# One stage for an attention's output and the next layer's projection, and two aggregation walks written out without loops

## The chip, the cores and the metric

The program runs on one core of a Trainium2 chip. The metric is the device time of one execution in microseconds (us), the median of several runs. The engines are TensorE (PE in the profile; its weight loads are PEld), VectorE (DVE), ScalarE (ACT), GpSimd (POOL) and SyncE (SP). Each has an instruction queue of its own, executed in order; they meet only at semaphores. SyncE and GpSimd also issue the DMA transfers spoken of here.

## The reference, cut to what matters

A graph of 3125 nodes with 256 features and 50,000 edges sorted by destination passes through four layers, each followed by a normalisation of rows. Layers 0 and 1 sum neighbours' rows (the aggregations). Layer 2 is two attentions in a row and a small network:

```python
def _ga_layer(h, src, dst, Wq, Wk, Wv, Wo, g, b):
    q = (h @ Wq).reshape(n, H, DK)
    k = (h @ Wk).reshape(n, H, DK)
    v = (h @ Wv).reshape(n, H, DV)
    e = jnp.sum(q[dst] * k[src], axis=-1) / np.sqrt(DK)
    ...
    agg = jax.ops.segment_sum(msg, dst, num_segments=n).reshape(n, H * DV)
    out = agg @ Wo
    return _layer_norm(out + h, g, b)
for l in range(Wq.shape[0]):
    h = _ga_layer(h, src, dst, Wq[l], Wk[l], Wv[l], Wo[l], ln_g[l], ln_b[l])
```

So the second attention's q, k and v are products of the first one's normalised output, row by row.

## The kernel before, in words

Nodes stand in `NB` = 25 blocks of 128 rows, edges in `K` = 416 pairs of an edge tile and a node block, walked in `NBATCH` = 52 batches of `G` = 8. The program is a sequence of stages. Each stage is one `Block` with a queue per engine, and a stage ends with a barrier of all engines and the clearing of its semaphores. The order is: tables, `aggregate` (first), `dense0`, `aggregate` (second), `dense1`, then for each of the two layers `project`, `attend`, `after_attention`, and last `mlp` and the stages of layer 3.

**`aggregate`.** GpSimd gathers 128 rows for each pair with an indirect DMA (L686), up to four batches ahead. This walk is a Python loop, so it is written out in the program. ScalarE makes one-hots of the destinations (L751, L755). TensorE multiplies each gathered tile with its one-hot (L724, L726, L728) and also counts edges between nodes with 8-bit products (L709). VectorE adds each product into `t.acc` (L823), makes one-hots of the sources for the next batch (L800 and five times L804, a `tensor_scalar` over 1600 16-bit elements), and merges counts (L814). SyncE stores a row of counts per batch (L860). The queues of TensorE, ScalarE, VectorE and SyncE are made by `over_batches`: the first four batches are written out, then a hardware loop takes four batches per turn, with register arithmetic for addresses and semaphore targets. For ScalarE and VectorE the last four batches are written out again (`last=True`). `each_batch`, which the attentions use, writes all 52 out:

```python
def each_batch(eng, step, lag=0):

    for i in range(NBATCH + lag):
        step(i, i % SLOTS)
```

**`project(layer)`**, one step per block: VectorE copies the block of `t.x` (L1284), TensorE turns it by two transposes (L933), ScalarE copies that out of its bank (L1330), TensorE multiplies with Wq (L1311), Wk and Wv (L1317). VectorE keeps the query (L1289), ScalarE copies k and v into a ring of two (L1336, L1337), SyncE stores them in DRAM for the gathers of the attention (L1346). GpSimd clears the whole accumulator `t.acc` at the start (L1295).

**`after_attention(layer)`**, a pipeline of five steps per block: VectorE divides the accumulated sums by the sum of weights (`total` L1892, `share` L1901, mean L1907), TensorE turns the block (L933) and multiplies it with Wo (L1939), ScalarE copying in between (L1952). Three steps later VectorE adds the residual (L1896) and takes the statistics (L903, L910). Then ScalarE takes the square root (L915), VectorE its reciprocal (L920), normalises (L926) and applies gain and offset (L1919, L1921) into `t.x`. Both stages wait for all their weights first (`load`, L879), and both walk the blocks by `over_bins`: six written out, a loop of two per turn, the rest written out.

`two_back(eng, signal, b)` waits until the block two back has released a buffer. All fp32 products appear in the trace as several passes.

Of the kernel before, what the change touches and what calls it, by code (L numbers as in the profile page):

```python
# [5 lines left out]
F32 = mybir.dt.float32  # L6
# [4 lines left out]
ALU = mybir.AluOpType  # L11
# [3 lines left out]
P = 128  # L15
N = 3125
E = 50000
D = 256
H, DK = 8, 32
HZ = DK + 1  # L20
W = H * HZ
# [36 lines left out]
def over_batches(eng, step, lag=0, last=False):  # L58

    for i in range(SLOTS):
        step(i, i)
    rounds = NBATCH // SLOTS - last
    with eng.Fori(1, rounds) as n:
        for slot in range(SLOTS):
            step(n * SLOTS + slot, slot)
    for i in range(rounds * SLOTS, NBATCH + lag):
# [7 lines that stand above are left out]
# [555 lines left out]
def aggregate(nc, t, d, phase, table, width, ones_column, first_group):  # L631
# [8 lines left out]
    with ExitStack() as ctx:  # L640
# [50 lines left out]
        def _(pe):  # L691
# [21 lines left out]
            def step(i, slot):  # L713
                pe.wait_ge(gathered[slot], (i - slot) * (16 * G // SLOTS) + 16 * G)
                for j in range(G):
# [16 lines left out]
                    if j == G - 2:  # L732
                        pe.wait_ge(added, k)
                        count(i, slot, SHARED)
                        count(i, slot, 5)
            over_batches(pe, step)

        @block.scalar
        def _(act):
            if first_group == 0:  # L740
                act.wait_ge(primed, len(ON_ACT))
                act.sem_inc(carried, len(ON_ACT))
            else:
                for n, c in enumerate(ON_ACT):
                    act.wait_ge(primed, n + 1)
                    act.activation(counts(c), t.row_counts[:, 1, edges(c)], ACT.Copy,
                                   scale=t.keep[:, first_group:first_group + 1]).then_inc(carried, 1)

            def find_onehots(k, half):
                for j in range(HG):  # L750
                    act.activation(onehot[:, half, j, :], t.node[:, :], ACT.Abs, scale=-1.0,  # L751
                                   bias=t.dst_at[:, bass.ds(k + j, 1)]).then_inc(distance_ready, 1)
                act.wait_ge(distance_ready, k + HG)
                four = onehot[:, half, :, :]
                act.activation(four, four, ACT.Relu, scale=-1.0, bias=1.0).then_inc(onehot_ready, 1)  # L755

            def keep_counts(i, slot, c):
                n = ON_ACT.index(c)
                act.wait_ge(chunk_done, i * NC + IN_TURN.index(c) + 1)
                if n == 0 and (in_loop(i) or i >= 2):  # L760
                    act.wait_ge(stored, (i - 1) * 16)
                    act.sem_inc(row_taken, 1)
                act.copy(t.row_counts[:, slot % 2, edges(c)], counts(c)).then_inc(copied, 1)  # L763
                act.wait_ge(copied, i * len(ON_ACT) + n + 1)
                act.sem_inc(copy_waited, 1)
                act.activation(counts(c), counts(c), ACT.Copy,  # L766
                               scale=t.keep[:, bass.ds(i + first_group + 1, 1)]).then_inc(carried, 1)

            find_onehots(0, 0)

            def step(i, slot):
                if in_loop(i) or i >= 1:
                    act.wait_ge(part_done, i * G)
                    act.sem_inc(onehot_free, 1)
                find_onehots(i * G + HG, 1)
                keep_counts(i, slot, 0)
                keep_counts(i, slot, 2)
                if in_loop(i) or i < NBATCH - 1:
                    act.wait_ge(part_done, i * G + HG)
                    act.sem_inc(onehot_free, 1)  # L780
                    find_onehots(i * G + G, 0)
                keep_counts(i, slot, 4)
                keep_counts(i, slot, 5)
            over_batches(act, step, last=True)

        @block.vector
        def _(dve):
# [40 lines left out]
            def step(i, slot):  # L828
                for j in range(G):
# [11 lines left out]
                        merge(i, slot, 3)  # L841
                    if j == 7:
                        merge(i, slot, SHARED)
            over_batches(dve, step, last=True)
            at = places(nc, mybir.EngineType.DVE, t.acc_at, K - 2, 2, (NB - 1) * W)
            add(K - 2, 0, at[0])
            add(K - 1, 1, at[1])
# [1 line left out]
        @block.sync  # L849
        def _(sp):  # L850
            def step(i, slot):
                at = sp.value_load(t.group_row[0:1, bass.ds(i + first_group, 1)], min_val=0, max_val=NP)
                sp.wait_ge(copied, (i + 1) * len(ON_ACT))
                sp.sem_inc(row_taken, 1)
                sp.wait_ge(merged, (i + 1) * len(ON_DVE))
                sp.sem_inc(row_taken, 1)
                if in_loop(i) or i >= 1:
                    sp.wait_ge(stored, i * 16)
                    sp.sem_inc(row_taken, 1)
                sp.dma_start(d.edge_counts[bass.ds(at, P), :], t.row_counts[:, slot % 2, :]).then_inc(stored, 16)  # L860
            over_batches(sp, step)
            sp.wait_ge(stored, NBATCH * 16)


# [1092 lines left out]
            load(sp, loads, loaded)  # L1957


def mlp(nc, t, d):  # L1960

    HC = HID // P
# [321 lines left out]
def program(nc, d):  # L2284
    with ExitStack() as ctx:
# [55 lines left out]
        counting.close()  # L2341
        dense1(nc, t, d)
        with nc.sbuf_tensor("queries", [P, NB * D], F32) as t.q:
            for layer in range(2):
                project(nc, t, d, layer)
                attend(nc, t, d, layer)
                after_attention(nc, t, d, layer)
        mlp(nc, t, d)
        with nc.sbuf_tensor("supports", [P, NB * SUP], F32) as t.z:
            project3(nc, t, d)  # L2350
# [54 lines left out]
```

## Time and profile before

| | us |
|---|---|
| median of 3 runs | 3720.14 (3719.24 to 3723.23) |
| the profiled execution | 3718.48 |
| its span, first to last instruction | 3716.7 |
| first aggregation, about | 105 to 703 |
| second aggregation, about | 786 to 1378 |
| `after_attention` of layer 0, about | 2332 to 2416 |
| `project` of layer 1, about | 2416 to 2499 |

The profile is that of one execution. Times are counted from the start of its span. An instruction's line is that of the kernel's text, which can be a helper's. "Idle before" is the time that an engine stood still ahead of an instruction, and the arrow names what ended it; "issue" means that nothing which the profile shows was waited for. Ends of TensorE's products are modelled.

### The profile page before, as it was taken

To read this page: it belongs to the slowest core of one execution; us is meant where nothing else is said; L and a number is where in the kernel's file an instruction comes from. 1 tells how busy PE (TensorE), PEld (TensorE's weight loads), DVE (VectorE), ACT (ScalarE), POOL (GpSimd) and SP (SyncE) were. 2 spreads that over 40 slices of the span, in tenths; PEclk is the share of its full clock that TensorE was granted. 3 is DMA by queue.
4 is the path that set the end of the run, shared out by engine and by line. 5 is a ranking of instruction groups with operands and counts; after the bars stand their busy time and mean duration, and the time that the engine had idled before them with its cause. 6 is when DMAs were issued, how large, how long until landed. Compare 5 with 4: busy or idle time off the path is not lost. (4 is left out here: it accounts for less than half of the span.)

```text
span 3716.7 us, 67220 instructions
## 1 busy us (share of the span) xinstructions
PE 2998.7 (81%) x15810; PEld 1992.8 (54%) x15810; DVE 2824.2 (76%) x6995; ACT 1922.0 (52%) x4826; POOL 1760.5 (47%) x1766
## 2 busy tenths in 40 slices
PE   3688888658888878288888888588888888679797
PEld 2344444434444445166666665375666666469644
DVE  5677777677787754629999999828999999732466
ACT  2577777557777763145555554135555555123201
POOL 3677777467777740025655554016555655000000
PEclk8899999979999999689999999689999999789899
DMA  4666667346676750147777775027777777010382
GB/s 133 172 216 220 216 212 222 124 135 216 216 221 213 220 166 0 53 142 208 212 209 203 206 210 159 6 102 212 212 206 207 211 208 203 11 36 18 115 300 91
DMA packets 295657, 617.17 MB, mean 166 GB/s; under 512 B 122977, under 2 KB 175894, under 8 KB 295446
## 3 DMA queue, kind: packets, MB, share of 16 engines
q0 software_dynamic: 119808, 385.20, 36.2%
q1 hardware_dynamic: 172128, 226.38, 17.8%
q10 hardware_dynamic: 3510, 3.20, 0.3%
q8 instruction: 81, 1.33, 0.1%
q14 instruction: 130, 1.06, 0.1%
HBM read 471.75 MB, written 142.88 MB: 165 GB/s over the span
## 5 line engine op out<-in xcount | busy, mean ns | idle before, releaser
L1524 POOL DMA_INDIRECT rows<-dram_kv,src_idx x832 | 786.3, 945 | 679.0 <-PE bank L1608 298.9
L686 POOL DMA_INDIRECT rows<-dram_x_parts,src_idx x832 | 890.8, 1071 | 298.5 <-issue 252.9
L709 PE MATMUL bank<-src_onehot_a,dst_onehot_a 128*128 128x512 fp8e4 (+1 forms) x3640 | 807.2, 357 | 48.6 <-DVE acc L823 48.5
L1608 PE MATMUL bank<-rows,edge_node 128*128 128x264 f32 x1664 | 554.5, 417 | 3.0 <-DVE acc L1827 2.9
L1561 PE MATMUL bank<-queries,node_edge 128*128 x1664 | 516.5, 394 | 10.4 <-DVE s L1734 5.7
L709 PEld LDWEIGHTS bank<-src_onehot_a,dst_onehot_a 128*128 128x128 bf16 x3640 | 322.0, 98 | 317.0 <-issue 79.3
L823 DVE TENSOR_TENSOR acc<-bank,acc 128x257 f32 (+1 forms) x832 | 351.1, 422 | 172.0 <-PE bank L728 109.3
L804 DVE TENSOR_SCALAR src_onehot_a<-node_halves,slot_half,slot_one 128x1600 uint16<-128x1600 uint16 x520 | 367.4, 708 | 0.0
L1827 DVE TENSOR_TENSOR acc<-bank,acc 128x264 f32 x832 | 352.4, 424 | 11.7 <-PE bank L1608 5.9
L763 ACT CAST row_counts<-bank 128x512 uint16<-128x512 f32 x416 | 240.1, 577 | 219.2 <-PE bank L709 219.1
L1561 PEld LDWEIGHTS bank<-queries,node_edge 128*128 128x128 f32 x1664 | 290.4, 195 | 63.2 <-issue 34.9
L724 PE MATMUL bank<-rows,onehot_a 128*128 128x257 bf16 (+1 forms) x832 | 228.6, 275 | 102.4 <-DMA rows<-dram_x_parts,src_idx 86.4
L1734 DVE TENSOR_TENSOR s<-bank,rows 128x512 f32<-128x512 f32 x416 | 281.2, 676 | 39.0 <-DMA rows<-dram_kv,src_idx 35.9
L1648 ACT ACTIVATE edge_node<-node,dst_at 128x128 f32<-128x128 f32 x832 | 306.5, 393 | 5.9 <-PEq L105 5.9
L766 ACT ACTIVATE bank<-bank,keep 128x512 f32<-128x512 f32 x416 | 275.4, 662 | 63.0 <-ACT row_counts L763 21.6
L1608 PEld LDWEIGHTS bank<-rows,edge_node 128*128 128x128 f32 x1664 | 277.8, 192 | 49.8 <-DVE rows L1810 6.5
L933 PE MATMUL bank<-ident,work 128*128 128x128 f32 x500 | 111.7, 322 | 225.8 <-DVE work L1284 86.4
L751 ACT ACTIVATE onehot_a<-node,dst_at 128x128 bf16<-128x128 f32 x832 | 263.4, 389 | 43.0 <-PE bank L696 42.6
L1810 DVE TENSOR_TENSOR rows<-rows,bank 128x512 f32<-128x512 f32 x416 | 282.7, 680 | 1.5 <-ACT rows L1686 1.1
L1741 DVE TENSOR_REDUCE scores<-s 128x16 f32<-128x512 f32 x416 | 278.7, 670 | 0.3
L814 DVE SCALAR_TENSOR_TENSOR row_counts<-row_counts,keep,bank 128x512 uint16<-128x512 uint16 (+1 forms) x312 | 191.1, 613 | 97.0 <-PE bank L709 70.7
L726 PE MATMUL bank<-rows,onehot_a 128*128 128x256 bf16 x832 | 227.5, 273 | 0.0
(294 smaller groups left out, 4765.6 us busy)
## 6 DMA issues: line engine op xcount, KB each, us to landing
dram_edge_counts<-row_counts SPq DMA_DIRECT2D x104, 800.0 KB, 4.1
rows<-dram_edge_counts SPq DMA_DIRECT2D x25, 800.0 KB
rows<-dram_counts_turned SPq DMA_DIRECT2D x25, 800.0 KB
counts_in<-dram_edge_counts SPq DMA_DIRECT2D x78, 192.0 KB
dram_counts_turned<-counts_out SPq DMA_DIRECT2D x78, 192.0 KB, 3.6
rows<-dram_x_parts,src_idx POOLq DMA_INDIRECT x832
rows<-dram_kv,src_idx POOLq DMA_INDIRECT x832, 3.9
dram_kv<-kv_out SPq DMA_DIRECT2D x50, 260.0 KB, 2.0
```

Source lines behind the costliest of these rows:

```text
L686: pool.indirect_dma_start(t.rows[:, slot, j, 0:3 * width // 2], None, table, bass.IndirectOffsetOnAxis(t.src_i[:, k:k + 1], 0)).then_inc(g ...
L709: mm = pe.matmul(counts(c), dst_onehot[:, ring, n, :], src_onehot[:, ring, n, :].bitcast(F8)[:, edges(c)], start=c in ON_DVE and n == 0, s ...
L804: dve.tensor_scalar(src_onehot[:, ring, n - 1, :], t.halves[:, :], t.slot_half[:, bass.ds(at + (n - 1), 1)], t.slot_one[:, bass.ds(at + (n ...
L823: dve.tensor_tensor(acc, part(j), acc, ALU.add).then_inc(added, 1)
L1524: pool.indirect_dma_start(t.rows[:, slot, j, :], None, d.kv, bass.IndirectOffsetOnAxis(t.src_i[:, k:k + 1], 0)).then_inc(gathered[slot], 16)
L1561: pe.matmul(t.ps[1 + j // 2 % 2][:, j % 2 * D:(j % 2 + 1) * D], onehot_t[:, j // HG, j % HG, :], t.q[:, bass.ds(bin_ * D, D)], start=True, ...
L1608: pe.matmul(t.ps[3 + j % 2][:, 0:W], onehot[:, slot, j, :], t.rows[:, slot, j, 0:W], start=True, stop=True).then_inc(part_done, 1)
L1648: act.activation(onehot[:, slot, j, :], t.node[:, :], ACT.Abs, scale=-1.0, bias=t.dst_at[:, bass.ds(k, 1)]).then_inc(distance_ready, 1)
L1734: dve.tensor_tensor(product[:, :, :], queries, t.rows[:, slot, j:j + 2, 0:D], ALU.mult).then_inc(product_ready, 1)
L1741: dve.tensor_reduce(scores[:, slot % 2, j * H:(j + 2) * H], product[:, :, :].rearrange("p a (h e) -> p (a h) e", h=H), AX_X, ALU.add).then ...
L1810: dve.tensor_tensor(out, values, w.to_broadcast([P, 2, H, DK]), ALU.mult).then_inc(message_ready, 1)
L1827: dve.tensor_tensor(acc, t.ps[3 + j % 2][:, 0:W], acc, ALU.add).then_inc(added, 1)
```

## The change

The four engine queues of `aggregate` that used `over_batches` use `each_batch`. `project` of layer 1 and `after_attention` of layer 0 are replaced by one stage, `after_and_project`, whose queues are written out for all blocks; `project(0)` and `after_attention(1)` stay as they are. In the new stage block o is projected some steps after its normalisation has written `t.x`: TensorE turns it at step o + 5 and multiplies at step o + 6. It has six loads ahead of it, the transposes and the query share a bank, the copy of `t.x` by VectorE is gone, the query is kept by ScalarE, and GpSimd's clearing of `t.acc` waits for the last mean.

```diff
-            over_batches(pe, step)
+            each_batch(pe, step)
...
-            over_batches(act, step, last=True)
+            each_batch(act, step)
...
-            over_batches(dve, step, last=True)
+            each_batch(dve, step)
...
-            over_batches(sp, step)
+            each_batch(sp, step)
...
+def after_and_project(nc, t, d, layer):
...
+        @block.vector
+        def _(dve):
+            dve.memset(kv[:, :, D:W], 0.0).then_inc(gap_ready, 1)
+            dve.wait_ge(loaded, 96)
+            for b in range(NB + 4):
+                par, o, q, a = b % 2, b - 3, 1 - b % 2, b - 4
...
+                    dve.tensor_tensor(t.work[:, par, 0:D].rearrange("p (h e) -> p h e", h=H), acc(b)[:, :, 0:DK],
+                                      share[:, par, :].unsqueeze(2).to_broadcast([P, H, DK]), ALU.mult
+                                      ).then_inc(mean_ready, 1)
+                if here(a):
+                    norm_rstd(dve, t, norm, a, par)
+                if here(o):
+                    norm_moments(dve, t, norm, o, q)
+                if here(a):
+                    two_back(dve, scaled, a)
+                    norm_apply(dve, t, norm, a, par, t.s1[:, par, :])
...
+        @block.gpsimd
+        def _(pool):
+            pool.wait_ge(mean_ready, NB)
+            pool.memset(t.acc[:, :], 0.0)
+
+        @block.tensor
+        def _(pe):
+            pe.wait_ge(loaded, 96)
+            for b in range(NB + 6):
+                par = b % 2
+                if here(b):
+                    pe.wait_ge(mean_ready, b + 1)
+                    two_back(pe, turned_copied, b)
+                    turn(pe, t, t.work[:, par, :], par, turned)
+                if here(b, 5):
+                    o = b - 5
+                    pe.wait_ge(finished, o + 1)
+                    two_back(pe, query_kept, o)
+                    for c in range(2):
+                        mm = pe.transpose(x_bank(o)[:, c * P:(c + 1) * P], t.x[:, o * D + c * P:o * D + (c + 1) * P],
+                                          t.ident[:, :])
+                    mm.then_inc(x_turned, 1)
+                if here(b, 1):
+                    o, q = b - 1, 1 - par
+                    pe.wait_ge(turned_copied, o + 1)
+                    two_back(pe, norm.summed, o)
...
+                if here(b, 6):
+                    o = b - 6
+                    pe.wait_ge(x_turned_copied, o + 1)
...
+                    mm.then_inc(query_done, 1)
+                    two_back(pe, kv_copied, o)
...
+                    mm.then_inc(kv_done, 1)
+
+        @block.scalar
+        def _(act):
+            act.wait_ge(gap_ready, 1)
+            for b in range(NB + 7):
+                par = b % 2
+                if here(b, 4):
+                    norm_std(act, t, norm, b - 4, par)
+                if here(b):
+                    act.wait_ge(turned, b + 1)
+                    two_back(act, product_done, b)
+                    act.copy(t.turned[:, par, 0:D], t.ps[par][:, 0:D]).then_inc(turned_copied, 1)
+                if here(b, 5):
+                    o = b - 5
+                    act.wait_ge(x_turned, o + 1)
+                    two_back(act, kv_done, o)
+                    act.copy(turned_x[:, o % 2, :], x_bank(o)[:, 0:D]).then_inc(x_turned_copied, 1)
+                if here(b, 6):
+                    o = b - 6
+                    act.wait_ge(query_done, o + 1)
+                    act.copy(t.q[:, o * D:(o + 1) * D], x_bank(o)[:, D:2 * D]).then_inc(query_kept, 1)
+                    act.wait_ge(kv_done, o + 1)
...
+                    act.copy(kv[:, o % 2, 0:D], t.ps[4 + o % 2][:, 0:D])
+                    act.copy(kv[:, o % 2, W:KV], t.ps[4 + o % 2][:, D:2 * D]).then_inc(kv_copied, 1)
...
-            for layer in range(2):
-                project(nc, t, d, layer)
-                attend(nc, t, d, layer)
-                after_attention(nc, t, d, layer)
+            project(nc, t, d, 0)
+            attend(nc, t, d, 0)
+            after_and_project(nc, t, d, 0)
+            attend(nc, t, d, 1)
+            after_attention(nc, t, d, 1)
```

## Rows read from the trace of the kernel before

**Rows 1.** Busy time by stage: stretch, length, each engine's busy us, clock, DMA.
```profile
2332.00:2416.00 84.00, 48.88 (x150) 32.02 (x150) 68.09 (x252) 16.18 (x51) 0.14 (x1) 0.67 0.02 7
```
**Rows 2.** The gathers, L686, second aggregation: duration, first and last start, waits.
```profile
L686 POOL DMA_INDIRECT rows<-dram_x_parts,src_idx x416: 942/946/1822, 786.6 to 1358.5; - x139
...
  issue: 126.4, 415
...
  PE bank L724: 42.4, 33
```
**Rows 3.** Instructions in order of time, GpSimd and VectorE: start, us, engine, line.
```profile
378.41 1.74 POOL L686 DMA_INDIRECT rows<-dram_x_parts,src_idx  x1 [0.30 <-issue]
...
379.34 0.69 DVE L804 TENSOR_SCALAR src_onehot_a<-node_halves,slot_half,slot_one 128x1600 uint16<-128x1600 uint16 x1
```
**Rows 4.** VectorE in order of time: first in the loop, then written out.
```profile
377.93 0.43 DVE L823 TENSOR_TENSOR acc<-bank,acc 128x257 f32 x1 [0.60 <-issue]
...
381.56 0.69 DVE L804 TENSOR_SCALAR src_onehot_a<-node_halves,slot_half,slot_one 128x1600 uint16<-128x1600 uint16 x1
...
383.48 0.69 DVE L804 TENSOR_SCALAR src_onehot_a<-node_halves,slot_half,slot_one 128x1600 uint16<-128x1600 uint16 x1
...
389.40 0.43 DVE L823 TENSOR_TENSOR acc<-bank,acc 128x257 f32 x1 [0.97 <-PE bank L728]
...
657.42 0.69 DVE L804 TENSOR_SCALAR src_onehot_a<-node_halves,slot_half,slot_one 128x1600 uint16<-128x1600 uint16 x1
...
659.02 0.86 DVE L804 TENSOR_SCALAR src_onehot_a<-node_halves,slot_half,slot_one 128x1600 uint16<-128x1600 uint16 x1
```
**Rows 5.** The gathers of the last two batches of each aggregation.
```profile
L686 POOL DMA_INDIRECT rows<-dram_x_parts,src_idx x16: 942/946/1422, 663.7 to 683.5; - x16
...
L686 POOL DMA_INDIRECT rows<-dram_x_parts,src_idx x16: 942/946/1567, 1338.6 to 1358.5; - x16
```
**Rows 6.** In order of time: the edges of the two stages.
```profile
2332.65 0.39 SPq L879 DMA_DIRECT2D sb_wo<-in_L_gnn_Wo  x1
...
2336.75 0.17 DVE L1892 TENSOR_SCALAR total<-acc 128x8 f32<-128x8 f32 x1 [5.55 <-DMA sb_ln_b<-in_L_gnn_ln_b]
...
2351.06 0.47 PE L933 MATMUL bank<-ident,work 128*128 128x128 f32 x1 [1.66 <-DVE work L1907]
...
2495.65 0.37 ACT L1336 COPY kv_out<-bank 128x256 f32<-128x256 f32 x1 [1.94 <-PE bank L1317]
...
2499.26 0.40 ACT L1648 ACTIVATE edge_node<-node,dst_at 128x128 f32<-128x128 f32 x1 [2.96 <-PEq L105]
```
**Rows 7.** In order of time: five loads of `dense1`, first issue and first use.
```profile
1378.04 0.40 SPq L879 DMA_DIRECT2D sb_Wl<-in_WlT  x1
...
1383.84 0.35 DVE L1143 TENSOR_SCALAR work<-acc,inv_deg 128x256 f32<-128x256 f32 x1 [10.30 <-DMA sb_beta<-in_L_gnn_beta]
```
**Rows 8.** ScalarE in order of time: k copies twenty blocks apart in `project`.
```profile
2434.04 0.37 ACT L1336 COPY kv_out<-bank 128x256 f32<-128x256 f32 x1 [1.89 <-PE bank L1317]
...
2490.33 0.37 ACT L1336 COPY kv_out<-bank 128x256 f32<-128x256 f32 x1 [1.88 <-PE bank L1317]
```
**Rows 9.** In order of time, `after_attention`: from a reciprocal to the next block's transposes.
```profile
2402.13 0.16 DVE L920 RECIPROCAL rstd<-std 128x1 f32<-128x1 f32 x1
...
2403.01 0.30 ACT L915 ACTIVATE std<-mv,eps 128x1 f32<-128x1 f32 x1
...
2404.98 0.48 PE L933 MATMUL bank<-ident,work 128*128 128x128 f32 x1 [1.40 <-DVE work L1907]
```
**Rows 10.** Busy time and clock, the first work of `project`, layer 1.
```profile
2421.70:2428.00 6.30, 6.16 (x16) 4.76 (x17) 0.72 (x3) 0.74 (x2) 0.00 (x0) 0.50 0.00 0
```
**Rows 11.** In order of time, and L926 in the first dense stage: min/median/max.
```profile
2415.86 5.60 POOL L1295 MEMSET acc<- 128x6600 f32 x1 [119.53 <-POOLq L105]
2415.93 5.67 DVE L1284 TENSOR_SCALAR work<-x 128x256 f32<-128x256 f32 x1 [0.85 <-PEq L105]
...
L926 DVE TENSOR_SCALAR x<-s,mv,rstd x25: 391/612/1149, 716.7 to 777.8; 128x256 f32<-128x256 f32 x25
```

82 lines of the change are left out of this document (added).

## The prediction

> **What bounds the kernel now.** The program is a row of stages, each ended by a barrier of all engines, so its time is the sum of the stages' lengths and a change is read in its own stages. First the busy time by stage: in the layer-0 output stage, `after_attention`, VectorE is busy for 68 of 84 us and TensorE for 49, at a mean granted clock of 0.67 [rows 1]. So that stage goes at VectorE's pace, and TensorE's half-clock stretches cost it little.
>
> Then the gathers of the aggregations. In the second one GpSimd issues 416, the first at 786.6 and the last at 1358.5, which is 1.378 us each and 11.02 us for a batch of eight. Before 415 of them it is idle only for the 0.30 us that the profile calls issue; it never waits for a buffer, while TensorE waits for gathered rows [rows 2]. So GpSimd's walk, which is written out already, sets the length of both aggregations. The loops that the change removes belong to engines that follow it. They can matter only through what they do to a gather: the shortest takes 0.94 us, so an undisturbed batch would take 8 x (0.94 + 0.30) = 10.0 us, and 1.0 us per batch is lost by some gathers being longer (up to 1.82 us).
>
> What makes them longer is seen where the two engines lie side by side: the gather at 378.41 takes 1.74 us, 0.80 more than an undisturbed one, while VectorE's one-hot (L804) runs from 379.34 for 0.69 us [rows 3]. How a one-hot and a gather fall on each other decides the pitch.
>
> **Part 1, the walks without loops.** The arithmetic is the same. What goes is the handling of registers and the branches. Two effects are seen on VectorE. In the loop the fourth one-hot of a batch starts 1.92 us after the third; in the last four batches, which VectorE already executes written out, 1.60 us. And ahead of the first addition of a batch it sits idle for 0.60 us, in each fourth batch, after the branch, 0.97 [rows 4]. Neither is on the path, as TensorE waits for rows anyway. But they move the one-hots against the gathers. The only rows of that are the gathers of the last two batches of either aggregation, which run beside written-out VectorE steps: 16 gathers from 663.7 to 683.5 and 16 from 1338.6 to 1358.5, 1.323 us each on average, 10.59 us per batch [rows 5]. Against 11.02 that is 0.43 us per batch. The loops hold 44 of 52 batches, in two aggregations 88: 88 x 0.43 = 38 us. Four batches are few, so I take three quarters, **28 us**. Bounds: all disturbance gone gives 88 x 1.0 = 88 us; one more collision like that of rows 3 in every batch costs 88 x 0.80 = 70 us.
>
> A rule of the Trainium skill bears on the same edit. Its page "Runtime: NRT & Kernel Launch", section "Instruction fetch mechanics", says that a taken branch to a target outside the pages at hand breaks the sequential prefetch, and the engine waits for a fetch. The trace agrees as far as it goes: 0.97 against 0.60 us at each fourth batch [rows 4]. With that alone on the path, 22 branches x 0.37 = 8 us would be gained instead of 28; it is hidden here, by rows 2.
>
> **Part 2, the merged stage.** I measure from the issue of the first weight load, 2332.65, to the first activation of the second attention, 2499.26: 166.6 us for `after_attention` and `project` of layer 1 [rows 6].
>
> *Head.* Three loads (512 KB) let VectorE start after 4.10 us [rows 6]. Six (1280 KB) are now waited for. Another stage's five (896 KB) take 5.80 us from first issue to first use [rows 7]; 1.70 us for 384 KB more makes 4.4 us per MB, so the six take about 7.4 us by size, and 5.6 by count (three more issues at 0.5). I take **6.4**.
>
> *Fill.* From VectorE's start to block 6's transposes takes 14.3 us [rows 6]. Until then the new stage does the same, as the projection of block 0 begins at TensorE's step 6.
>
> *Steady steps.* The old projection has a pitch of 56.29 / 20 = 2.81 us, TensorE's work with no gap [rows 8]: two transposes (256 columns) and three weights of four passes over 256 columns each (3072 columns), so by columns 0.22 us a pair of transposes and 0.86 a weight. A step of the new stage has two pairs and four weights: 3.89 us. VectorE needs about 2.7 (68 us for 25 blocks [rows 1]) and gives up the copy of x; ScalarE gets the query's copy. But there is a round through all three engines: std for step b+1 is queued on ScalarE behind the k and v copies of step b, VectorE's reciprocal of it is ahead of the next block's mean, and TensorE's step b+2 begins with that mean. Its price: two copies of 0.37 and std 0.30 if nothing overlaps, and from the reciprocal to the transposes one block on 2.85 us [rows 8, 9]: 3.9 us at most, against a step of 3.89. So TensorE stays the bound, with no slack to speak of.
>
> *Sum.* Steps 6 to 24: 19 x 3.89 = 73.9. Step 25 without its first transposes 3.67, four steps of transposes and projection 11.2, the last 2.6: together 91.4.
>
> *Clock.* The old projection starts with 6.3 us at a granted clock of 0.50 (the 1.2 GHz level) after TensorE had stood idle [rows 10]. The new one begins its dense part after a sparse fill. I take 3 us lost (bounds 0 and 3.2).
>
> *The clearing of the accumulators.* GpSimd's memset of 5.60 us ran at the head of `project`, where VectorE's first copy took 5.67 us beside it; most of that lay under the weight loads. It now starts when the last mean is done. The normalisation (L926), 0.39 us when undisturbed, reaches 1.15 us beside GpSimd's work in the first dense stage [rows 11]. So block 20's normalisation will wait for the memset: by the round above it would start some 1.3 us after the mean's end, so it is 4.3 us late. TensorE takes up its result with about 1.7 us in hand; **2.6 us** of TensorE waiting (bounds 0 and 5.6).
>
> *Tail.* From the last k copy to the next stage 3.61 us [rows 6], as before.
>
> Sum: 6.4 + 14.3 + 91.4 + 3 + 2.6 + 3.6 = 121.3 against 166.6: **45 us less** (38 to 53 by the bounds). The removed barrier and the second wait for weights are inside the difference; the kv stores have a whole step each and are hidden by it.
>
> **Total.** The profiled execution took 3718.5 us, 1.8 above its span. 3718.5 - 45 - 28 = 3645.5. The median of the three runs lies 1.7 us above that execution, so I expect a median of 3647.
>
> **The rivals.** *Aggregations unmoved, or moved by the branches alone*: the gathers go on at 11.0 us per batch. For: the loop's batches average the same in both aggregations, while single ones vary, so the order of collisions may simply find its old mean; against: rows 5. Gain 45 and 0 to 8: 3667 to 3675. *Collisions all but gone*: 10.0 to 10.4 us per batch, 55 to 88 us in the walks: 3587 to 3620. Against: even the few written-out batches hold lengthened gathers (1.42 and 1.57 us in rows 5). *The round of three engines sets the step*: a few semaphores late and a step takes 4.6 instead of 3.89 us, 19 x 0.7 = 13 us: 3660. *The merged stage does not overlap*, each step as long as the old two together, 2.81 and about 3.0 us (84 us less some 8 at the ends, for 25 blocks [rows 1]): 19 x 1.95 = 37 us given back, 3684 with the walks faster. *Slower*: the earlier one-hots strike one more gather in each batch, 0.80 us x 88 = 70 us lost where I have 28 gained: 3745. This decides from 45 / 88 = 0.51 us more per batch on, a pitch above 11.5, which single batches with a gather of 1.82 us do reach [rows 2].
>
> **How the numbers follow.** My forecast 0.50, aggregations unmoved 0.27, collisions gone 0.08, the round 0.07, no overlap 0.03, slower 0.05. The likeliest gives 3647, by itself 3635 to 3660. The range reaches up over the unmoved aggregations, with the bounds of the merged stage, to 3684, and down to 3622, where the walks give the whole 38 us and the merged stage 53 with rounding; outside it lie most of the third case and the last. About 0.2% (7 us) is what can be told from no change. Only the last case is slower by more, 0.04, and 0.02 fall within it: faster 0.94.
>
> **What would show it.** Right: one stage in the place of two, about 121 us from the first load to the second attention; its steady TensorE pitch 3.9 us at full clock, with VectorE and ScalarE idle waiting for TensorE; a normalisation of about 5 us beside the memset, and one gap of TensorE there. In both aggregations gathers closer than 1.33 us on average, GpSimd still without a wait, the distance from third to fourth one-hot 1.6 us throughout. Wrong: gathers still at 1.378 us; steps above 4.2 us with TensorE waiting for VectorE's mean; or GpSimd waiting for TensorE in an aggregation, which would mean that another engine has become the bound.

## The result and the profile after

The changed kernel takes 3656.1 us, the median of four runs (3654.3 to 3660.3), beside 3721.7 for the kernel before: ratio 0.9825, 95% interval 0.9808 to 0.9842. The prediction said 3647 in a range of 3622 to 3684. The profiled execution took 3654.3, its span is 3652.5, which is 64.2 us less than before. The predicted 73 us and the measured 64 stand against each other so:

| us against before | predicted | profile after |
|---|---|---|
| gathers of the two walks | -28 | -22.0 (10.8 and 11.2) |
| merged stage, first load to second attention | -45.3 (121.3) | -44.5 (122.1) |
| all else | 0 | +2.3 |

The first view is that of the gathers, L686, in the first and in the second walk of the kernel after: count, duration in ns (min/median/max), first and last start, and what ended the idle time before them in the second.

```profile
L686 POOL DMA_INDIRECT rows<-dram_x_parts,src_idx x416: 942/946/1948, 115.2 to 674.2; - x139
...
L686 POOL DMA_INDIRECT rows<-dram_x_parts,src_idx x416: 942/946/1812, 775.4 to 1336.1; - x139
...
  issue: 126.4, 415
```

The second walk's gathers now span 560.7 us instead of 571.9 [rows 2]: 1.351 us each, 10.81 per batch. GpSimd still never waits for a buffer; its idle time is the same 126.4 us. So the whole gain is in the length of single gathers. The next rows, GpSimd and VectorE of the kernel after in order of time, show what lengthens them and what the missing loop moved.

```profile
378.32 1.35 POOL L686 DMA_INDIRECT rows<-dram_x_parts,src_idx  x1 [0.30 <-issue]
...
378.88 0.68 DVE L804 TENSOR_SCALAR src_onehot_a<-node_halves,slot_half,slot_one 128x1600 uint16<-128x1600 uint16 x1
...
379.98 0.94 POOL L686 DMA_INDIRECT rows<-dram_x_parts,src_idx  x1 [0.30 <-issue]
...
380.47 0.85 DVE L804 TENSOR_SCALAR src_onehot_a<-node_halves,slot_half,slot_one 128x1600 uint16<-128x1600 uint16 x1
...
381.23 1.19 POOL L686 DMA_INDIRECT rows<-dram_x_parts,src_idx  x1 [0.30 <-issue]
...
381.61 0.69 DVE L804 TENSOR_SCALAR src_onehot_a<-node_halves,slot_half,slot_one 128x1600 uint16<-128x1600 uint16 x1
...
385.89 0.43 DVE L823 TENSOR_TENSOR acc<-bank,acc 128x257 f32 x1 [0.41 <-issue]
```

The gathers of 1.35 and 1.19 us meet a one-hot, and both end just after it: 379.67 against 379.56, 382.42 against 382.30. The gather of 379.98 meets one as well, but there it is the one-hot that takes longer, 0.85 us. The gather of [rows 3] too ended just after its one-hot, 380.15 against 380.03. But it had begun while VectorE's other one-hot instruction of the batch, L800, was running in the kernel before:

```profile
378.27 0.82 DVE L800 TENSOR_TENSOR dst_onehot_a<-node,slot_dst 128x640 bf16<-128x640 f32 x1
```

In `tiny_onehots` below 100 gathers begin so, and all of them end 0.81 to 0.83 us after L800. Here that would be 379.91, so by this measure 0.55 of the 0.80 us lost belong to L800 and 0.24 to the one-hot. In the kernel before, 66 gathers begin beside L800 and end with an L804 in this way. They lose 35.5 of the 104.5 us that all gathers lose over 0.945 us each. In the changed kernel it is 30, with 18.9 of 82.5 us: 16.6 of the 22 us gained lie there.

The third and the fourth one-hot (378.88 and 380.47) are 1.59 us apart, 1.64 in the median of the 102 batches where it was 1.92; and the idle time ahead of a batch's first addition is the written-out 0.41, where the loop had 0.60 [rows 4].

The edges of the merged stage in order of time (they answer to [rows 6]), and under them TensorE's dense part, steps 6 to 24: length, busy time of the five engines, clock, DMA share, GB/s.

```profile
2314.20 0.39 SPq L879 DMA_DIRECT2D sb_wo<-in_L_gnn_Wo  x1
...
2321.68 0.17 DVE L2014 TENSOR_SCALAR total<-acc 128x8 f32<-128x8 f32 x1 [7.33 <-DMA sb_wv<-in_L_gnn_Wv]
...
2335.60 0.44 PE L933 MATMUL bank<-ident,work 128*128 128x128 f32 x2 [1.11 <-DVE work L2029]
...
2432.56 0.37 ACT L2113 COPY kv_both<-bank 128x256 f32<-128x256 f32 x1 [1.35 <-PE bank L2086]
...
2436.30 1.28 ACT L1648 ACTIVATE edge_node<-node,dst_at 128x128 f32<-128x128 f32 x4 [3.09 <-PEq L105]
```

```profile
2335.60:2410.45 74.85, 74.85 (x380) 63.77 (x380) 51.87 (x183) 32.44 (x111) 3.94 (x1) 1.00 0.17 65
```

Head 7.48, fill 13.92, nineteen steps 74.85 (3.94 each, TensorE busy for all of it at full clock), then 22.1 to the last k copy and 3.74 to the second attention. In the 22.1 lies the clearing of the accumulator; GpSimd, VectorE and TensorE around it:

```profile
2406.51 5.60 POOL L2049 MEMSET acc<- 128x6600 f32 x1 [130.65 <-DVE work L2029]
...
2407.81 4.44 DVE L926 TENSOR_SCALAR s<-s,mv,rstd 128x256 f32<-128x256 f32 x1
...
2406.78 0.38 PE L2065 MATMUL bank<-ident,x 128*128 128x128 f32 x2
...
2408.73 1.03 PE L2086 MATMUL bank<-sb_wk,turned_x 128*128 128x256 f32 x4
...
2413.23 0.69 PE L2065 MATMUL bank<-ident,x 128*128 128x128 f32 x2 [2.61 <-DVE x L2043]
2413.71 1.99 PE L2073 MATMUL bank<-sb_wo,turned 128*128 128x256 f32 x4
2415.49 1.47 PE L2080 MATMUL bank<-sb_wq,turned_x 128*128 128x256 f32 x4
2416.80 1.03 PE L2086 MATMUL bank<-sb_wk,turned_x 128*128 128x256 f32 x4
```

The normalisation of block 20 takes 4.44 us, where 0.39 is undisturbed [rows 11], and ends at 2412.25, right after the memset (2412.11). TensorE waits 2.61 us for it, and then goes mostly at half clock: transposes, Wo and Wq take 3.57 us from the first start to that of Wk (granted clock 0.56), against 1.95 a step earlier (2406.78 to 2408.73).

### The profile page after: what moved, and what is told of

It reads as the page before. It is cut to its first block and busy times, and to the rows that moved or that the text cites. A ratio compares the mean times of both kernels' runs of the same rounds, so it can differ in the third digit from the quotient of the medians.

```text
span 3652.5 us, 60891 instructions
## 1 busy us (share of the span) xinstructions
PE 2986.4 (82%) x15810; PEld 1997.0 (55%) x15810; DVE 2812.8 (77%) x6944; ACT 1928.2 (53%) x4851; POOL 1738.9 (48%) x1766
## 5 line engine op out<-in xcount | busy, mean ns | idle before, releaser
L686 POOL DMA_INDIRECT rows<-dram_x_parts,src_idx x832 | 868.7, 1044 | 300.0 <-issue 252.8
L804 DVE TENSOR_SCALAR src_onehot_a<-node_halves,slot_half,slot_one 128x1600 uint16<-128x1600 uint16 x520 | 377.3, 727 | 0.0
L933 PE MATMUL bank<-ident,work 128*128 128x128 f32 x450 | 97.2, 314 | 196.9 <-DVE work L1284 73.2
```

Source lines behind the costliest of these rows:

```text
L686: pool.indirect_dma_start(t.rows[:, slot, j, 0:3 * width // 2], None, table, bass.IndirectOffsetOnAxis(t.src_i[:, k:k + 1], 0)).then_inc(g ...
L804: dve.tensor_scalar(src_onehot[:, ring, n - 1, :], t.halves[:, :], t.slot_half[:, bass.ds(at + (n - 1), 1)], t.slot_one[:, bass.ds(at + (n ...
```

## The experiments

**One part each.** `walks` is the kernel before with only the four queues of both walks written out; `stage` has only the merged stage.

The edit of `walks`, four times, and the reverse of it on the changed kernel, which makes `stage`:

```diff
-            over_batches(pe, step)
+            each_batch(pe, step)
...
-            each_batch(pe, step)
+            over_batches(pe, step)
```

> The kernel before with the four engine queues of both aggregations written out, nothing else. If the two parts add up as the traces say (gathers 1.347 and 1.351 us apart instead of 1.373 and 1.378), the gathers of the two walks end 10.8 and 11.2 us earlier and the kernel is about 20 us faster, 3701. Rival, the walks gain only by what stands behind them (a shorter program, other places in memory): 3715 or more. By the prediction's own term it would be 28 us faster, 3693.

> The merged stage alone, the walks with their loops as before. First load to second attention 122 us instead of 166.6, so 44 to 45 us faster, about 3677; the gathers of both walks 1.373 and 1.378 us apart as before. If the walks' gain came from the merged stage's longer program or its tiles, the gathers would be closer here too and it would be 3657.

`walks`: 3701.6, ratio 0.9942 (0.9927 to 0.9958), 20 us. `stage`: 3672.4, ratio 0.9866 (0.9848 to 0.9885), 49 us. Together 70, where both in one kernel give 66: the parts add up within their intervals. The gathers of `walks`:

```profile
L686 POOL DMA_INDIRECT rows<-dram_x_parts,src_idx x416: 942/946/1954, 116.5 to 677.9; - x139
...
L686 POOL DMA_INDIRECT rows<-dram_x_parts,src_idx x416: 942/946/1830, 780.1 to 1342.8; - x139
```

They span 561.4 and 562.7 us, close to the 559.0 and 560.7 of the changed kernel. In `stage` the second walk spans 567.3 us where it was 571.9, though nothing of it was edited: a walk can differ by some 5 us from one kernel to the next. The merged stage lasts 125.1 there, not 122, as its first dense step took 6.67 us, at half clock for a part (see the end):

```profile
2330.24 0.39 SPq L879 DMA_DIRECT2D sb_wo<-in_L_gnn_Wo  x1
...
2455.36 1.28 ACT L1648 ACTIVATE edge_node<-node,dst_at 128x128 f32<-128x128 f32 x4 [3.09 <-PEq L105]
```

**Whose loop.** `dve_only` is the kernel before with VectorE's queue alone written out, `others_only` with those of TensorE, ScalarE and SyncE. For `dve_only`:

```diff
-            over_batches(dve, step, last=True)
+            each_batch(dve, step)
```

> The kernel before with only VectorE's queue of both aggregations written out. My theory: what moves the gathers is where VectorE's one-hots stand, and VectorE's own registers and branches set that, so this alone gives most of the gain of all four queues: gathers at 1.35 us, 15 to 20 us faster, about 3703. Rival: VectorE follows TensorE's products, and TensorE's loop sets when they come; then nothing is gained here, gathers at 1.37 to 1.38 us and 3718 to 3722.

> The kernel before with the queues of TensorE, ScalarE and SyncE written out and VectorE's loop kept. My theory: the third and fourth one-hot stay 1.92 us apart and the gathers 1.37 to 1.38 us, so no gain, 3716 to 3722. Rival (TensorE's loop sets the order): gathers at 1.35 us and 3703.

`dve_only`: 3706.2, ratio 0.9955 (0.9939 to 0.9971). `others_only`: 3724.7, ratio 1.0007 (0.9998 to 1.0016), nothing. First `dve_only`, then `others_only`:

```profile
L686 POOL DMA_INDIRECT rows<-dram_x_parts,src_idx x416: 942/947/1952, 115.1 to 680.8; - x139
...
L686 POOL DMA_INDIRECT rows<-dram_x_parts,src_idx x416: 942/947/1822, 782.4 to 1339.6; - x139
```

```profile
L686 POOL DMA_INDIRECT rows<-dram_x_parts,src_idx x416: 942/947/1947, 112.4 to 680.6; - x139
...
L686 POOL DMA_INDIRECT rows<-dram_x_parts,src_idx x416: 942/947/1827, 783.0 to 1353.3; - x139
```

1.363 and 1.343 us per gather against 1.369 and 1.374; the third and fourth one-hot are 1.64 us apart (median) in the one and 1.92 in the other. Most of the gain comes from VectorE's queue, an engine that the gathers never wait for by a semaphore. TensorE's loop, on the engine with the most busy time of the walk, is worth nothing. Which of the two effects on VectorE counts, the distance of the one-hots or the idle time behind the branch, no run separates. Nor does the count of gathers beside L800 alone explain it: `others_only` has 27 of them in place of 66, and loses nearly as much more in other collisions.

**Narrow one-hots, and halved ones.**

The three are edits of the changed kernel. `tiny_onehots` leaves out all but 2 of the 1600 columns of each one-hot of L804 from the third batch on:

```diff
+                    wide = NP // 2 if i < 2 else 2
-                    dve.tensor_scalar(src_onehot[:, ring, n - 1, :], t.halves[:, :],
+                    dve.tensor_scalar(src_onehot[:, ring, n - 1, 0:wide], t.halves[:, 0:wide],
```

`halves` writes each one-hot as two instructions in a row, and `spread_halves` gives the same halves numbers of their own and issues them apart: one after each addition (after the first, behind L800), one more behind each of the first two merges.

```diff
+                    for h in range(2):
+                        part_ = slice(h * NP // 4, (h + 1) * NP // 4)
+                        ts = dve.tensor_scalar(src_onehot[:, ring, n - 1, part_], t.halves[:, part_],
...
+                        find_ends(i + 1, (slot + 1) % SLOTS, (0, 2, 3, 4, 6, 7, 9, 10)[j])
```

> The changed kernel, but from the third batch on VectorE's one-hots (L804) cover 2 columns instead of 1600, so the counts of edges come out of stale one-hots; everything else is done. My theory: every gather above 0.95 us is one that met a one-hot, so all gathers take 0.94 to 0.95 us and lie 1.25 us apart, 9.97 us per batch, and each walk's gathers end some 40 us earlier: 80 us in all, about 3575. If GpSimd then catches up with TensorE, whose own work needs about 10.0 us per batch, it waits for a buffer at times and the pitch is 10.0 to 10.4: 3575 to 3610. Rival, the long gathers come from the transfers or from other work of VectorE (the additions, L823): gathers stay at 1.35 us apart and 3650.

> The changed kernel with each one-hot (L804) written as two instructions of 800 columns. Theory: a gather that meets a one-hot waits at most for 0.35 us instead of 0.69, so what the gathers lose, 0.80 us per batch, is about halved: 0.4 x 104 = 40 us, 3615; VectorE gets five more instructions per batch at perhaps 0.06 us each, and with 10.0 us of work per batch it may become the bound at 10.4 (3625). Rival, the wait is for the pair of halves as for one (they follow each other without a pause): nothing gained, 3650 to 3660.

> The changed kernel with each one-hot as two instructions of 800 columns, but no two of them in a row: an addition, a merge or the other one-hot lies between any two. With the halves in a row the gathers came 10.61 us per batch apart, one gather in each batch still lengthened by 0.4 us. Theory: a gather waits for one half at most, and between two halves VectorE does not hold it: pitch 10.3 to 10.45, 15 to 30 us less than with the halves in a row, 3608 to 3622. Rival: the rhythm settles again on a fixed collision per batch, 10.6 and 3636; or the later one-hots hold up TensorE's counts: GpSimd waits and it is slower than 3640.

`tiny_onehots`: 3580.8 (ratio 0.9624, 0.9601 to 0.9647). The gathers of its second walk:

```profile
L686 POOL DMA_INDIRECT rows<-dram_x_parts,src_idx x416: 942/946/1811, 739.6 to 1261.1; - x139
...
  issue: 126.4, 415
```

521.5 us: 1.257 each, 10.05 per batch, and GpSimd still waits for nothing. So nearly all of what the gathers lose goes with the length of L804 (0.06 to 0.09 us per batch are left); the additions, as many as before, take no part. It does not show that L804 does it alone: L800 is as long as before, but the gathers that begin beside it do so near its end here and mostly lose 0.02 to 0.06 us. Another 75 us lie there, beside the 22 that the change fetched.

`halves`: 3637.9 (0.9775, 0.9752 to 0.9798). The pitch is 10.61 in nearly every batch, not the 10.4 or less that was expected. Its gathers, and one of them beside L800 and the two halves that it meets:

```profile
L686 POOL DMA_INDIRECT rows<-dram_x_parts,src_idx x416: 945/949/1887, 769.4 to 1320.9; - x139
...
406.43 0.81 DVE L800 TENSOR_TENSOR dst_onehot_a<-node,slot_dst 128x640 bf16<-128x640 f32 x1
...
406.72 1.38 POOL L686 DMA_INDIRECT rows<-dram_x_parts,src_idx  x1 [0.30 <-issue]
...
407.49 0.88 DVE L806 TENSOR_SCALAR src_onehot_a<-node_halves,slot_half,slot_one 128x800 uint16<-128x800 uint16 x2
```

The gather ends at 408.10, before the pair of halves does (408.37). So it does not wait for the pair as for one, and the rival is wrong. But the rhythm repeats: in nearly every batch the same gather is hit by 0.43 us and another by 0.16. The hit of 0.43 is not a half's in the main. The gather began while L800 ran, which the edit leaves whole, and ended some 0.85 us after it (it ends at 407.24); 99 gathers begin so in this kernel, and 95 of them end 0.82 to 0.85 us after L800. The hit of 0.16 comes from a half that runs when the gather begins: such a gather ends 0.82 us after the half.

`spread_halves`: 3597.7 (0.9673, 0.9654 to 0.9692), 58 us less than the changed kernel and 40 less than `halves`, where 15 to 30 were expected. The second walk of it:

```profile
L686 POOL DMA_INDIRECT rows<-dram_x_parts,src_idx x416: 942/946/1896, 745.5 to 1278.0; - x139
...
  PE bank L728: 7.9, 26
```

532.5 us, 10.27 per batch, in the first walk 10.15; GpSimd now waits for TensorE at times (26 gathers, 7.9 us; in `walks` it was 2, 0.6 us). In its first walk some 360 of the 416 gathers overlap a half, and 15 are longer than 1.05 us. That the order matters beyond the length is shown (10.61 against 10.04 us, the most frequent pitch of either, with the same halves). The 0.57 us between them are about the two hits of `halves`, 0.43 and 0.16, and the larger is gone because only 17 gathers begin beside L800 in the two walks, where 99 did; L800 mostly starts 0.4 us into a gather, which then takes 0.95 us. Why the rhythm settles there and not elsewhere stays open.

**The stage: clearing and loads.**

`clear_by_block` and `early_start`, two edits of the changed kernel:

```diff
-            pool.wait_ge(mean_ready, NB)
-            pool.memset(t.acc[:, :], 0.0)
+            for b in range(NB):
+                pool.wait_ge(mean_ready, b + 1)
+                pool.memset(t.acc[:, b * W:(b + 1) * W], 0.0)
...
-            dve.wait_ge(loaded, 96)
+            dve.wait_ge(loaded, 48)
...
-            load(sp, loads, loaded)
+            load(sp, after, loaded)
+            load(sp, loads[3:], loaded_next)
```

> The changed kernel with the accumulator cleared block by block, each piece after its mean, instead of at once after the last mean. Theory: the 2.6 us for which TensorE waits at step 25 are the whole memset standing in the way of one normalisation; in pieces of about 0.32 us it is hidden, and the half-clock products after that wait (1.6 us) go too: merged stage 118 instead of 122, 4 us less. Rival: each piece delays a normalisation in each step by up to 0.3 us, and the round of three engines passes 3.94 us per step: steps of 4.1 to 4.2 us, the stage 122 to 126 us.

> The changed kernel with the six loads under two semaphores: VectorE and TensorE start after Wo, gain and offset, and TensorE waits for Wq, Wk, Wv only ahead of the first projection. Theory: the head falls from 7.5 us to the 4.1 of three loads, stage 122 to 118.7, 3.4 us less in all. Rival: the six transfers share the queues and the first three land later than 4.1 us, so half of it at most; or the fill runs longer at half clock.

Both are the same as the changed kernel within the intervals: 3654.4 (0.9819, 0.9795 to 0.9842) and 3655.7 (0.983, 0.9805 to 0.9855). Their stages tell more. In `clear_by_block` steps 6 and 24 of TensorE, the second ending where the wait was:

```profile
2338.89:2345.40 6.51, 6.51 (x21) 5.41 (x22) 2.56 (x10) 1.12 (x3) 0.64 (x2) 0.60 0.00 0
2412.37:2416.32 3.95, 3.95 (x21) 3.49 (x21) 2.30 (x7) 1.75 (x6) 0.32 (x1) 1.00 0.18 67
```

The wait at step 25 is gone and with it the half clock behind it, 4.4 us in the changed kernel (2.78 from the end of step 24 to step 25 and 1.62). But step 6 took 6.51 us at a granted clock of 0.60 (0.50 is the 1.2 GHz level), where the changed kernel needed 3.95 at 1.00, and the head was 1.1 longer: the stage lasted 120.9 instead of 122.1. In `early_start` the first load, VectorE's start and the second attention:

```profile
2312.33 0.39 SPq L879 DMA_DIRECT2D sb_wo<-in_L_gnn_Wo  x1
...
2317.63 0.17 DVE L2015 TENSOR_SCALAR total<-acc 128x8 f32<-128x8 f32 x1 [5.15 <-DMA sb_ln_b<-in_L_gnn_ln_b]
...
2432.83 1.28 ACT L1648 ACTIVATE edge_node<-node,dst_at 128x128 f32<-128x128 f32 x4 [3.05 <-PEq L105]
```

The head is 5.30, not 4.10: the three first loads land later beside the three others, as the rival had it. The stage takes 120.5, not 118.7.

**The round.** `half_products` leaves out half of the sums of q, k and v.

```diff
-                    for c in range(2):
-                        mm = pe.matmul(x_bank(o)[:, D:2 * D], turned_x[:, o % 2, c * P:(c + 1) * P], wq[:, c, :],
+                    mm = pe.matmul(x_bank(o)[:, D:2 * D], turned_x[:, o % 2, 0:P], wq[:, 0, :],
```

> The changed kernel with half of the sums of the query, key and value products in the merged stage left out (one of the two weight chunks each). It measures how long the round of ScalarE, VectorE and TensorE is when TensorE has 1.29 us less per step (three chunks of 0.43 us). If TensorE alone sets the step, it falls from 3.94 to 2.65 us. If the round is what my prediction gave as its upper price, 3.9 us, the step stays at 3.7 to 3.9 with TensorE waiting for VectorE's mean. In between, VectorE's own 2.7 us per block would set it: about 2.75.

3641.8 (0.9794, 0.9774 to 0.9814). TensorE's first product of four steps in a row:

```profile
2375.84 0.44 PE L933 MATMUL bank<-ident,work 128*128 128x128 f32 x2 [1.05 <-DVE work L2029]
...
2378.55 0.44 PE L933 MATMUL bank<-ident,work 128*128 128x128 f32 x2
...
2382.42 0.44 PE L933 MATMUL bank<-ident,work 128*128 128x128 f32 x2 [1.05 <-DVE work L2029]
...
2385.13 0.44 PE L933 MATMUL bank<-ident,work 128*128 128x128 f32 x2
```

The steps last 2.71 and 3.87 us in turn, 3.29 on average; every second one waits for VectorE's mean. None of the three cases foreseen came alone. In a step that waits, the round shows: from the k copy behind a step's products (2378.69) to the end of the mean that it holds up (2382.36) it takes 3.67 us, and TensorE starts 0.06 later. The same round in the changed kernel, ScalarE, VectorE and TensorE:

```profile
2375.15 0.37 ACT L2113 COPY kv_both<-bank 128x256 f32<-128x256 f32 x1 [1.35 <-PE bank L2086]
...
2376.02 0.16 DVE L920 RECIPROCAL rstd<-std 128x1 f32<-128x1 f32 x1 [1.07 <-ACT std L915]
...
2378.41 0.41 DVE L2029 TENSOR_TENSOR work<-acc,share 128x256 f32<-128x256 f32 x1
...
2378.95 0.38 PE L933 MATMUL bank<-ident,work 128*128 128x128 f32 x2
```

It takes 3.67 us here too (2375.15 to 2378.82), and TensorE begins its next step 0.13 us behind the mean; from step 8 to 24 it is 0.06 to 0.14, in every other step the 0.06 of a TensorE that waits. So the round is as long as the step of 3.94 us, with 0.08 in hand at most. The average of 3.29 is no measure of it, as the round holds up only every second step there.

**Loops elsewhere, and all together.** `no_bin_loops` is the changed kernel with `over_bins` written out (the edit below); `together` joins it with `spread_halves`, `early_start` and `clear_by_block`.

```diff
-    with eng.Fori(3, (NB - 1) // 2) as n:
...
+    for b in range(NB + lag):
+        step(b, b % 2)
```

> The changed kernel with the block loops of all other stages (dense stages, the first projection, the second output stage, the network) written out as well. In the output stage written-out blocks of VectorE come 2.72 us apart and those of the loop 3.03: 0.3 us for 18 blocks, 5 us in that stage. If the loops cost as much in each of the seven stages that VectorE sets, about 25 us, 3630; if only where VectorE is the bound, 5 to 12 us, 3645 to 3651. Rival: the longer program costs as much in loading code as the branches did: 3656.

> All that gained something, in one kernel: the changed kernel with the spread half one-hots, without block loops, with the two semaphores for the loads and with the accumulator cleared block by block. By sum: 58 us from the one-hots, 21 from the block loops, and in the merged stage 2.2 from the earlier start and 4.3 from the clearing, if the half-clock products do not take them back (2.6 us in one of the two kernels): 3570 to 3580. Rival: the effects overlap or disturb the rhythm of the gathers (a pitch of 10.23 instead of 10.10 us per batch is 6 us per walk): 3580 to 3600.

`no_bin_loops`: 3634.8 (0.9773, 0.9757 to 0.9789), 21 us. Nearly all of it lies in three stages, not seven: `dense1` 9.9 us, the second output stage 5.0 as computed, the last stage 7.1; the merged stage is 2.8 longer, again by half clock in its first dense step. For `dense1`, its first load and that of the stage behind it (1356.92 and 1538.56 in the changed kernel):

```profile
1354.40 0.41 SPq L874 DMA_DIRECT2D sb_Wl<-in_WlT  x1
...
1526.10 0.38 SPq L874 DMA_DIRECT2D sb_wq<-in_L_gnn_Wq  x1
```

`together`: 3570.5 (ratio to the kernel before 0.9607, 0.9591 to 0.9623), 86 us below the changed kernel, as the sum said. Its gathers, and its merged stage:

```profile
L681 POOL DMA_INDIRECT rows<-dram_x_parts,src_idx x416: 942/949/1960, 114.2 to 640.3; - x139
...
L681 POOL DMA_INDIRECT rows<-dram_x_parts,src_idx x416: 942/949/1894, 741.3 to 1274.1; - x139
...
2242.66 0.38 SPq L885 DMA_DIRECT2D sb_wo<-in_L_gnn_Wo  x1
...
2358.91 1.28 ACT L1654 ACTIVATE edge_node<-node,dst_at 128x128 f32<-128x128 f32 x4 [3.03 <-PEq L100]
```

The walks take 526.1 and 532.8 us, the stage 116.3.

## Why the prediction was right, and where it was off

*What bounds the walks.* Right. GpSimd's gathers set both, loops of other engines matter only through the one-hots, and with these narrowed the pitch is 10.05 us, as the undisturbed 10.0 said. The collision of [rows 3] was read too simply: its 0.80 us was put on the one-hot of L804 alone, while by the measure above 0.55 of it is L800's. *Which queue.* The prediction put both effects on VectorE, and `dve_only` against `others_only` shows that it is VectorE's queue, though not which of the two effects.

*The size of that gain.* This is the term that was mis-sized: 28 us, three quarters of 38, against 22.0 in the gathers and 20 in `walks`. Its source, 32 gathers at 1.323 us [rows 5], was a favourable sample: written out through, the walk settles at 1.347 and 1.351, and the "closer than 1.33 on average" that I named as a sign did not come. A third of the gathers' loss of 1.0 us per batch was expected to go; 0.8 is still there.

*The merged stage.* 122.1 against 121.3, with terms that partly cancel: the head 7.48 instead of 6.4 (in the other kernels with the same loads it was 7.4 to 8.6, so it is the six loads and not chance; the rule of 4.4 us per MB gave 7.4 and was averaged with a lower count); fill 13.9 for 14.3; the step 3.94 for 3.89. The clearing is as worked out: 4.44 us for the normalisation of block 20, 2.61 of TensorE waiting. What lay behind that wait was missed: 1.6 us at half clock. The 3 us of half clock that were put at the start of the dense part did not fall there in this kernel (step 6 took 3.95), so this term has nearly the size by another place. That the stage came out within 1 us is in part luck: with the same loads and clearing it took 122.1 to 122.4 us where step 6 went at full clock (the changed kernel, `spread_halves`, `tiny_onehots`) and 124.9 to 125.5 where it did not (`stage`, `halves`, `no_bin_loops`).

*The round of three engines* was priced at 3.9 at most, against a step of 3.89, with no slack to speak of. The traces bear that out: 3.67 us from the k copy to the mean, and 0.08 us in hand at most. Whether the 0.05 us by which the step exceeds 3.89 are the round's is not shown.

*The rule on fetching* (the Trainium skill, "Runtime: NRT & Kernel Launch", section "Instruction fetch mechanics"). The extra idle time behind VectorE's branch is gone, as the first of a batch's additions now waits 0.41. That the branches of TensorE, ScalarE and SyncE were hidden is shown: `others_only` takes them out and gains nothing. VectorE's own goes together with its register handling in `dve_only`, so its share is not known. The rival that rested on it, 3667 to 3675, is out by the time measured.

*All else* was taken as unchanged and cost 2.3 us; 1.5 of it is a later first gather (115.2 for 113.7), which lies between 112.4 and 116.5 in the kernels shown and so tells nothing of the change.

## What to carry to other kernels

An engine with spare time can set the pace of another through the moments at which it starts an instruction; look at the length of single instructions of the bounding engine and lay all of the other engine's beside them, those at its start as well as the one at its end. To gain from such a collision, shorten the instruction that collides and put other work between its pieces (58 us here), before taking loops away (20 us). Merging two stages pays as far as their engines' work overlaps (here 44 of 167 us), down to the busy time of the engine that has most or to the round through the engines, whichever is longer (here they are equal within 0.1 us per step). What ran in the joint between them (here a memset) has to find a new place.

## What the runs showed of the hardware

In the changed kernel 226 gathers take over 1.05 us. Of these, 151 began before the L804 that they met and ended 0.11 to 0.13 us after it (379.67 against 379.56, 382.42 against 382.30); 72 began while it ran and ended 0.82 us after it. A normalisation that meets a memset ends 0.14 us after it. So VectorE and GpSimd do not meet at semaphores alone. The Trainium skill, page "SBUF — State Buffer", sections "SBUF: two separate sides" and "Who interferes with whom", has VectorE's two-port operations and GpSimd take one pair of ports as a lock held for the whole instruction, whichever starts first; its section "A bandwidth-pool intuition that's wrong (but worth ruling out)" gives about 115 ns from the end of the one to that of the other. This trace agrees that one of the two waits, and with the 0.115 us. It does not agree that whichever starts first keeps the other out until it ends: those 151 gathers had started first and still waited. When in a gather the one-hot begins decides who waits. Of the gathers that meet a single one-hot, 35 had it begin in their first 0.15 us and lost at most 0.05 us; 53 had it begin 0.20 to 0.40 us into them, and all ended 0.12 us after it; 62 had it begin at 0.48 to 0.60 us, and there in 61 cases the one-hot took longer (0.82 us in the median, 0.69 undisturbed) and the gather 0.95.

The same dense start of TensorE (step 6) took 3.95 us at a clock of 1.00 in the changed kernel and 6.51 at 0.60 in `clear_by_block`, although nothing that TensorE executes differs; other kernels of this study with the same TensorE queue fell on either side (6.67 us in `stage`). The fill ahead of it differs: from VectorE's start to step 6 it took 13.92 to 14.07 us in the four kernels where the granted clock stayed at 1.00 (the changed kernel, `spread_halves`, `tiny_onehots`, `together`) and 13.49 to 13.84 in the six others with the merged stage. In the four the clock had risen to 1.00 at 7.8 to 8.0 us before step 6; in the six it had risen earlier, 8.1 to 8.8 us before, and fell to 0.50 again 1.3 to 2.0 us before step 6. What sets the moment of the rise is not shown, so up to 2.7 us of any comparison of this stage is not the edit's.
